# Own orders for the slots behind the last scores, and rows and first weights ahead of the other weights

## The edit

The common loop of slots ends with the last scores (`range(0, NU)`), and the steps behind it are written out for each engine. In the first layer, `scale2` of the last three units goes from GpSimd to VectorE. SyncE's order of loads at both handovers is new. In the second layer, TensorE makes the last unit's output after the first product of tile 0, and the rows are turned in bank 2.

```diff
-        mG, mX, mY = bank[0:6], bank[6], bank[7]
+        mG, mX, mY = bank[0:6], (bank[6], bank[2]), bank[7]
...
-                sp.wait_ge(s["st_mm"], ME * NU * (L + 1))
-                first_weights(0, 0)
-                sp.wait_ge(s["pv_mm"], NU * (L + 1))
-                experts(L, EARLY[L], EXP[L])
...
+                if L == 0:
+                    sp.wait_ge(s["st_mm"], ME * NU)
+                    first_weights(0, 0)
+                    sp.wait_ge(s["pv_mm"], NU)
+                    experts(0, EARLY[0], E0)
+                    sp.wait_ge(s["pad_done"], 16 * (E0 + 2 * E1))
+                    rows_there()
+                    load(0, 0)
+                    sp.wait_ge(s["tabled0"], 1)
+                else:
 
                     sp.wait_ge(s["fb_added"], UB)
                     sp.dma_start(out[:, 0:TB, :], X[:, 0:TB, :]).then_inc(s["stored"], 16)
+                    rows_there()
+                    load(0, 0)
+                    sp.wait_ge(s["tabled1"], 1)
+                    load(1, 1)
+                    sp.wait_ge(s["st_mm"], ME * 2 * NU)
+                    first_weights(0, 0)
+                    first_weights(1, 1)
+                    sp.wait_ge(s["resid"], 2 * NT - UT)
+                    sp.dma_start(out[:, TB:NT - UT, :], X[:, TB:NT - UT, :]).then_inc(s["stored"], 16)
+                    sp.wait_ge(s["pv_mm"], 2 * NU)
+                    experts(1, EARLY[1], EARLY[1] + 1)
                     sp.wait_ge(s["resid"], 2 * NT)
-                    sp.dma_start(out[:, TB:NT, :], X[:, TB:NT, :]).then_inc(s["stored"], 16)
-                sp.wait_ge(s[f"tabled{L}"], 1)
+                    sp.dma_start(out[:, NT - UT:NT, :], X[:, NT - UT:NT, :]).then_inc(s["stored"], 16)
+                    experts(1, EARLY[1] + 1, E1)
 
                 def step(i, u, prev, nxt):
-                    if nxt:
+                    if nxt and not (L == 1 and isinstance(i, int) and i == 0):
                         load(i + 1, 1 - u)
                         first_weights(i + 1, 1 - u)
...
-            sp.wait_ge(s["cnt_mm"], 1)
             ffn(0)
...
-                    if g_ is not None:
+                    if g_ is not None and k < NU:
                         scale2(g_)
...
@@ TensorE, layer 0, behind the common slots @@
+                    norm2_turned(last - 3)
+                    maxima_turned(last)
+                    weigh(last - 1, 0)
+                    scores_turned(last, 0)
+                    gates(last - 3)
...
+                    output(last - 1, 1)
+                    scores_turned(last, 6)
+                    norm2_turned(last - 2)
+                    scores_turned(last, 7)
+                    scores_turned(last, 8)
+                    gates(last - 2)
+                    scores_turned(last, 9)
+                    prefix(last - 2)
+                    norm2_turned(last - 1)
+                    weigh(last, 0)
+                    gates(last - 1)
+                    weigh(last, 1)
+                    prefix(last - 1)
+                    output(last, 0)
+                    output(last, 1)
+                    norm2_turned(last)
+                    gates(last)
+                    prefix(last)
...
@@ TensorE, experts of layer 1 @@
                     first(i, u)
+                    if L == 1 and isinstance(i, int) and i == 0:
+
+                        last_output()
+                        pe.wait_ge(s["resid"], 2 * NT)
...
-            attention(1)
-            pe.wait_ge(s["resid"], 2 * NT)
-            ffn(1)
+            last_output = attention(1)
+
+            pe.wait_ge(s["exped"], ME * 2 * NU)
+            ffn(1, last_output)
...
@@ VectorE @@
+                def scale2(u):
+                    U = NU * L + u
+                    dv.wait_ge(s["rstds"], nth_norm(L, u + 3))
+
+                    dv.wait_ge(s[f"scattered{U % 2}"], 64 * (U // 2))
+                    dv.wait_ge(s["x2T_mm"], U - 1)
+                    for x in range(UT):
+                        inc(v.tensor_scalar(xn2[:, U % 2, x], X[:, UT * u + x], mv[:, 1, x, 0:1], rstd[:, 1, x:x + 1],
+                                            ALU.subtract, ALU.mult), "xn2s")
```

More of the change, by code:

```diff
@@ L405, in first_weights, with rows_there @@
                                  ).then_inc(s[f"fw_in{u}"], 16)
-                sp.wait_ge(s["st_mm"], ME * NU * (L + 1))
-                first_weights(0, 0)
-                sp.wait_ge(s["pv_mm"], NU * (L + 1))
-                experts(L, EARLY[L], EXP[L])
[L412 to L417, removed]
+                def rows_there():
+                    for par in range(2):
+                        sp.wait_ge(s[f"scattered{par}"], 16 * UT * 2 * scatters(L, par))
+                    sp.wait_ge(s[f"led{L}"], 1)
                 def load(i, u):
@@ L424, in load @@
                     sp.dma_start(xt[:, u, :], xs[L][bass.ds(r, P), :]).then_inc(s[f"xt_in{u}"], 16)
-                load(0, 0)
-                if L == 1:
+                if L == 0:
[8 more added lines that the diff above has]
+                else:
                     sp.wait_ge(s["fb_added"], UB)
                     sp.dma_start(out[:, 0:TB, :], X[:, 0:TB, :]).then_inc(s["stored"], 16)
+                    rows_there()
[9 more added lines that the diff above has]
+                    experts(1, EARLY[1], EARLY[1] + 1)
                     sp.wait_ge(s["resid"], 2 * NT)
-                    sp.dma_start(out[:, TB:NT, :], X[:, TB:NT, :]).then_inc(s["stored"], 16)
-                sp.wait_ge(s[f"tabled{L}"], 1)
+                    sp.dma_start(out[:, NT - UT:NT, :], X[:, NT - UT:NT, :]).then_inc(s["stored"], 16)
+                    experts(1, EARLY[1] + 1, E1)
                 def step(i, u, prev, nxt):
-                    if nxt:
+                    if nxt and not (L == 1 and isinstance(i, int) and i == 0):
                         load(i + 1, 1 - u)
@@ L474, in _ @@
             ffn(1)
-            sp.wait_ge(s["stored"], 32)
+            sp.wait_ge(s["stored"], 48)
             results_out(sp, 1)
@@ L707, in ffn1 @@
                 gp.wait_ge(s["tabled1"], 1)
-                gp.wait_ge(s["stored"], 32)
+                gp.wait_ge(s["stored"], 48)
                 def step(i, u, prev, nxt):
@@ L958, in attention @@
                 pe.wait_ge(s["kblked"], (L * NB + 1) * ROUNDS)
-                for k in range(0, LAST):
+                for k in range(0, NU):
                     n, a, e, p = (unit_at(k, lag) for lag in (-1, 0, 1, 2))
@@ L1027, in attention @@
                         on(a, scores, 15)
+                last = NU - 1
+                if L == 0:
+                    norm2_turned(last - 3)
[3 more added lines that the diff above has]
+                    gates(last - 3)
+                    scores_turned(last, 1)
+                    scores_turned(last, 2)
+                    weigh(last - 1, 1)
+                    scores_turned(last, 3)
+                    prefix(last - 3)
+                    scores_turned(last, 4)
+                    output(last - 1, 0)
+                    scores_turned(last, 5)
+                    output(last - 1, 1)
[16 more added lines that the diff above has]
+                    prefix(last)
+                else:
+                    maxima_turned(last)
+                    weigh(last - 1, 0)
+                    scores_turned(last, 0)
+                    scores_turned(last, 1)
+                    scores_turned(last, 2)
+                    weigh(last - 1, 1)
+                    scores_turned(last, 3)
+                    scores_turned(last, 4)
+                    output(last - 1, 0)
+                    scores_turned(last, 5)
+                    scores_turned(last, 6)
+                    output(last - 1, 1)
+                    scores_turned(last, 7)
+                    scores_turned(last, 8)
+                    scores_turned(last, 9)
+                    weigh(last, 0)
+                    weigh(last, 1)
                 if L == 0:
@@ L1030, in attention, with last_output, ffn @@
                     t.matmul(bD[:, 0:E0], ones[:], cum[:, NT], start=True, stop=True).then_inc(s["cnt_mm"], 1)
-            def ffn(L):
+                def last_output():
+                    output(last, 0)
+                    output(last, 1)
+                return last_output
+            def ffn(L, last_output=None):
                 E, nk = EXP[L], (K0, K1)[L]
@@ L1047, in turn_x @@
                     for k in range(KC):
-                        m = transpose(mX[:, k * P:(k + 1) * P], xt[:, u, k * P:(k + 1) * P])
+                        m = transpose(mX[L][:, k * P:(k + 1) * P], xt[:, u, k * P:(k + 1) * P])
                     m.then_inc(s["xtT_mm"], 1)
@@ L1243, in attention @@
                         on(e, exponent, 9)
+                last = NU - 1
+                if L == 0:
+                    x2T_out(last - 3)
+                    m_out(last)
+                    exponent(last, 0)
+                    rstd_of(NU)
+                    exponent(last, 1)
```

(106 more changed lines are left out.)

## What the kernel has to compute

```python
x = x + xattn_0(layernorm(x), ctx)          # 16 heads, softmax over 154 keys
h = layernorm(x)
scores = sigmoid(h @ gate.T + bias)         # 9 experts
top, sel = top_k(scores, 2)
cw = one_hot(sel) * (top / sum(top))
x = x + sum(cw[:, e] * ((silu(h @ w1[e].T) * (h @ w3[e].T)) @ w2[e].T) for e in range(9))   # hidden 704
x = x + xattn_1(layernorm(x), ctx)          # causal mask
h = layernorm(x)[first 1024 rows]           # 8 experts, hidden 1024, choices given as an input
x = x + scatter_add(gelu(h @ u1[e]) @ u2[e] * weight) + bias
```

## The kernel as it stood

| | before |
|---|---|
| time, median of 3 | 989.99 us (987.61 to 991.4) |
| profiled execution | 987.18 us, span 985.7 us |
| TensorE matmul busy | 834.0 us (85%) |
| VectorE, ScalarE, GpSimd busy | 314.7, 290.0, 309.5 us |
| mean granted TensorE clock | 0.916 |
| DMA | 155.88 MB, mean 158 GB/s |

### Profiler output for the unedited kernel

One profiled execution on the slowest core, in us unless ns is written; L12 is line 12 of the kernel. 1 busy time (PEld: TensorE's weight loads), 2 busy tenths in 40 slices (PEclk: granted clock), 3 DMA queues, 4 the chain that ended last, 5 costly groups with the idle time before them and its releaser, 6 DMA issues. The chain is left out here.

```text
span 985.7 us, 18146 instructions
## 1 busy us (share of the span) xinstructions
PE 834.0 (85%) x6382; PEld 698.5 (71%) x6383; DVE 314.7 (32%) x905; ACT 290.0 (29%) x582; POOL 309.5 (31%) x354
## 2 busy tenths in 40 slices
PE   5388988884399999999999973889998729999996
PEld 3255666653399889999999952576775429999995
DVE  4265556723231111122121213566756100000000
ACT  2154645441021111212122120056554502222120
POOL 4442355344103220000000025846863002223232
PEclk9578999995599999999999995789999969999999
DMA  7523233011767776665666623634322186666661
GB/s 250 186 83 78 55 96 99 31 44 50 307 224 201 206 212 233 230 217 207 216 233 231 230 81 102 210 84 124 113 88 75 65 337 203 169 198 171 175 191 22
DMA packets 58348, 155.88 MB, mean 158 GB/s; under 512 B 9265, under 2 KB 43057, under 8 KB 48817
## 3 DMA queue, kind: packets, MB, share of 16 engines
q1 hardware_dynamic: 47968, 136.29, 41.7%
q0 software_dynamic: 10320, 18.79, 7.2%
HBM read 127.77 MB, written 27.29 MB: 157 GB/s over the span
## 5 line engine op out<-in xcount | busy, mean ns | idle before, releaser
L1062 PE MATMUL bank<-xtT,arena 128*128 128x128 f32 x2256 | 265.2, 277 | 0.0
L1062 PEld LDWEIGHTS bank<-xtT,arena 128*128 128x128 f32 x2256 | 260.2, 194 | 0.1
L1071 PE MATMUL last<-arena,hidT 128*128 (+1 forms) x848 | 193.7, 379 | 1.5 <-DVE xy L1683 0.8
L1071 PEld LDWEIGHTS last<-arena,hidT 128*128 128x128 f32 x848 | 156.3, 190 | 20.9 <-issue 2.3
L1460 DVE TENSOR_REDUCE nmax<-bank 128x2 f32<-128x308 f32 x256 | 113.0, 472 | 122.3 <-PE bank L831 96.5
L831 PE MATMUL bank<-fast 96*128 96x308 f32 x256 | 95.6, 396 | 38.1 <-DMA fast<-queries 21.2
L688 POOL DMA_DIRECT2D ffn<-xy x40 | 22.0, 549 | 289.9 <-DVE xy L1680 289.9
L1162 ACT ACTIVATE arena<-bank 128x512 f32<-128x512 f32 x160 | 92.7, 596 | 64.4 <-PE bank L866 50.9
L831 PEld LDWEIGHTS bank<-fast 96*128 96x128 f32 x256 | 49.7, 203 | 64.4 <-issue 42.6
L1255 ACT COPY xtT<-weighed 128x256 f32<-128x256 f32 x63 | 23.5, 372 | 191.7 <-PE weighed L733 191.6
L1668 DVE TENSOR_TENSOR hidT<-arena,bank 128x512 f32<-128x512 f32 x40 | 27.5, 688 | 147.1 <-PE bank L1062 147.0
(11 more groups left out here) (201 smaller groups left out, 1001.1 us busy)
## 6 DMA issues: line engine op xcount, KB each, us to landing
arena<-in_w SPq DMA_DIRECT2D x40, 1408.0 KB, 6.0
arena<-in_u SPq DMA_DIRECT2D x31, 1024.0 KB, 4.9
fast<-queries SPq DMA_DIRECT2D x48, 256.0 KB, 3.9
queries<-arena SPq DMA_DIRECT2D x32, 256.0 KB, 2.1
xy<-rows SPq DMA_DIRECT2D x63, 128.0 KB, 4.9
arena<-in_w SPq DMA_DIRECT2D x9, 768.0 KB, 10.7
ffn<-xy POOLq DMA_DIRECT2D x40, 128.0 KB, 3.6
rows<-xtT SPq DMA_DIRECT2D x17, 128.0 KB, 5.6
```

Source lines behind the costliest of these rows:

```text
L1062: m = t.matmul(dst, w[:, k, n * P:(n + 1) * P], xtT[:, u, k, :], start=k == 0, stop=k == KC - 1)
L1071: m = t.matmul(mY[:, 0:D], hidT[:, u, c * P:(c + 1) * P], arena[:, bass.ds(e * SW[L] + c * D, D)], start=c == 0, stop=c == nk - 1)
```

## Expected

It took chains of waits, and behind them a queue of weights, to bound the attention-to-experts handover, not arithmetic or bandwidth as such. 990 less 13 (first layer) less 2 (second) gave 975, rounded to 974.5 us, range 966 to 983.

## On the chip

Run time went down by 1.5%.

The changed kernel took 973.95 us (median of 4 runs, 971.45 to 976.88) against 988.8 us for the kernel before on the same chip (4 runs): a ratio of 0.9853, 95% interval 0.9815 to 0.9892, or 14.5 us gained (10.7 to 18.3). The profiled execution took 975.75 us, span 974.3.

What follows compares the result with a forecast made beforehand.

Steps and rivals of the forecast that it cites:

- The main cause: First handover from attention to experts: over 5 MB of expert weights, issued only behind the token count, queue before the rows.
- the first term: First layer, last scatter's issue to first tile: 12.2 us, estimated 5 without the queue of weights, a gain of 7.
- The second term: First layer, last units' routing: rescaling on VectorE and routing under exponentials bring the count forward 6 to 10 us; 2 taken back.
- The gain side: First layer, before the count: rescaling on VectorE and earlier units' routing under the last exponentials, count 6 to 10 us earlier.
- The side taken back: First layer, before the count: 2 us lost to delayed scatters of the middle units and a last weighing held in TensorE's order.
- The mechanism named for that loss: First layer: early weights delay the middle units' scatters; TensorE's order holds the last weighing behind the previous unit's turning; 2 us.
- The third term: Second layer's handover: the stall moves by one tile, to the third tile's rows, and mostly stays; gain 2 us, between 0 and 6.

Runs made afterwards that it cites:

- a second job: The changed kernel itself, unaltered, run once more against the kernel before in another job: 977.52 us (5 runs), ratio 0.9853 (0.9830 to 0.9876).
- Three more kernels: Changed kernel with the first layer's weights late again (ratio 0.9936), with the second layer's part undone (0.9901), with the third tile ahead of four experts (0.9863).

## Afterwards

### Why the prediction was right in its sum, and where its terms were off

**What it said.** 974.5 us, from 990 less 13 at the first handover and less 2 at the second. Measured: 973.95 us against 988.8, and in a second job a ratio of 0.9853 again. The main cause was right, two of the three terms were too large, and the close agreement of the sum is in part luck.

**The main cause, and the first term.** The gain comes mostly from one thing: the first layer's expert weights, over 5 MB, used to be issued behind the count of tokens, so that the last scatters had to share the DMA engines with them and the first tile's rows stood behind them. They now go out while the attention still runs. The prediction gave this 7 us, by an estimate of 5 us from the last scatter's issue to the first tile, which measured 4.7. From the count to the first turned tile 18.43 us became 10.90, so 7.5. With this part alone added to the kernel before the stretch was 10.81 us and the kernel took 980.35 us against 990.61, ratio 0.9899 (0.9858 to 0.9940); with this part alone taken out of the changed kernel the stretch was 18.26 us and the gain fell to 6.3 us. The Trainium skill, in "DMA: Bandwidth & Descriptors", section "Queues, rings and completion order", says that each DMA engine consumes the descriptors of one queue in ring order and takes turns between queues packet by packet. The traces fit both halves: rows from SyncE's own queue needed 5.80 us from issue to the turned tile behind the weights and 2.14 without them; scatters from GpSimd's queue, beside the same weights, let the loads follow after 6.43 us instead of 2.55. One sentence of the prediction was off here: that bandwidth as such does not bound the handover. While the weights passed it did (246 to 258 us: DMA share 0.91 and 1.01, 319 and 419 GB/s); the gain comes from moving these bytes under attention, where a share of 1.00 stood at 228 to 234 us with TensorE busy for 2.76 of the 6 us.

**The second term, the tail of the first layer: the step that was mis-sized.** The prediction said that the count would come 6 to 10 us earlier through the rescaling on VectorE and the earlier units' routing under the last exponentials, and took 2 us back. The gain side was there: from the last unit's residual sum (where VectorE adds the attention's last output to the rows) to the count 18.7 us (225.51 to 244.21) became 9.3 (231.71 to 240.98). No run takes the rescaling on VectorE and the new order of the routing apart, so what each of them brought is not shown. The side taken back was three times too small: that residual sum itself came 6.7 us later, 35.9 instead of 29.2 us behind the last turning of the score maxima, a point up to which the change leaves the waits as they were. Net 2.8 us in this pair; over all traces the count stands 47.9 and 46.7 us behind that point with the old orders and 42.6 to 45.1 with the new ones, so 1.5 to 5.3, on average 3.7, where the prediction had 6. About half of the loss is the place of the last weighing in TensorE's order, behind the turning of the unit before: it started 4.4 us later, and with it moved ahead the 4.4 us came back, with 3.0 us at the last output, 3.5 at the count and 2 to 3 us in the time (0.9822 against 0.9853, intervals 0.9801 to 0.9843 and 0.9830 to 0.9876). Some 2 us are the clock: the two halves of the last output took 2.04 and 2.07 us at half clock here (1.10 and 1.74 in the kernel before), and in a second trace of the changed kernel, where they took 1.10 and 1.13, the residual sum stood at 33.8 us instead of 35.9. The gates and prefix sums of the unit before still stand ahead of the last output; no run moves them, so their share is not shown.

**The mechanism named for that loss was half wrong.** The prediction blamed early weights that delay the scatters, with TensorE's order behind them. TensorE's order was right. The scatters held nothing up: the last rescaling started at 233.19, at once behind the reciprocal deviations (rstd) that it needs (232.95 + 0.20):

```profile
232.95 0.20 ACT L1202 ACTIVATE rstd<-rstd 128x2 f32<-128x2 f32 x1
...
233.19 0.74 DVE L1625 TENSOR_SCALAR arena<-X,mv,rstd 128x256 f32<-128x256 f32 x2 [0.60 <-ACT rstd L1202]
```

In the kernel with nothing but the early weights added the count came no later than before (46.7 against 47.9 us behind the last maxima), and with the new orders it stood at 42.59 with late weights and at 42.57 with early ones, each with the last output at full clock. The rescaling of the unit before waited for VectorE's own order: its rstd was there at 210.25, and it ran at 215.33, directly behind the routing of the unit before that.

**The third term, the second layer.** The prediction said that the stall would move by one tile and mostly stay, for 2 us, between 0 and 6. It moved, and 0.65 us came of it in the pair of traces (36.97 to 36.32 us from the first weights' issue to the second product; 0.5 to 1.3, on average 0.9, over the traces with and without the part). Where it read that the first rows landed 15.76 us after their issue, the line (792.13) is that of the second tile's rows; the first tile's were issued at 789.24 and turned at 802.83, 13.6 us later. The forecast did not hang on that. The cause is as forecast: four experts, 4 MB, were issued ahead of the third tile's rows, and TensorE idled 15.5 us. With the third tile's rows issued ahead of them it idled 3.7 us there and the first tile's second product came 11 us earlier; but TensorE then idled 4.90 us for the fourth tile, and one tile later 4.0 of the 11 us remained.

**The sum.** The prediction took 7, 6 and 2 us off, 15 in all, and put 975 down as 974.5. By the traces the parts are 7.5 + 3.7 + 0.9 = 12.1 us: the first term was 0.5 us too small, the second 2.3 and the third 1.1 too large. By the times the gain was 14.5 us (10.7 to 18.3) and, measured again, 14.6 (12.3 to 16.9). So 12.1 us is inside the first interval, 0.2 us below the second, and 2.4 to 2.5 short of both values; without this rest the sum would have been some 3 us too hopeful, and that it hit within 1 us is luck. Up to 1.6 us of the rest may belong to the second term, whose traces run from 1.5 to 5.3 us, mostly with the clock. The other stretches that the change touches show none of it: from the last maxima of the second layer to the last turned scores it took 13.5 us in all eight traces, with the old order and the new, and from the second product to the end 168.8 us before and after. The stretches that it leaves alone differ by up to 8.2 us (191.3 to 199.5, up to the first layer's last maxima) and 4.2 us (503.7 to 507.9, from the first tile to the second layer's last maxima) from one trace to the next, and one trace of each kernel does not tell scatter from effect there. How much of the rest is such scatter stays open. With the second layer's part undone the kernel took 980.81 us, ratio 0.9901 (0.9862 to 0.9940), 4.8 us worse than the change by the values and within their joint uncertainty; its trace shows under 1 us of that.

### What to carry to other kernels

A small load that the next stage starts with is as late as the bytes issued ahead of it in its queue (here 2.1 us from issue to use with the queue empty, 11.7 us behind 4 MB): look for large loads whose buffers have been free for a while, and issue them as soon as the last reader is done, not at the next convenient wait. Reordering only the queue mostly moves such a stall (of 11 us gained at one tile 4 were left at the next) unless the bytes also fit under work that is already there. And when steps of several units are written out by hand for an engine that works in order, place the last unit's longest chain first: a short step ahead of it that waits on another engine holds up the chain (4.4 us at its start here).

### What the runs showed of the hardware that I had not expected

The granted clock made most of a difference of 2.6 us in one handover between two executions of the same kernel. Windows of the first trace of the changed kernel and of its repeat (window, length, PE busy, PEld, DVE, ACT, POOL, PEclk, DMA share, GB/s), one fence each:

```profile
216.00:222.00 6.00, 5.88 (x68) 3.24 (x76) 0.15 (x2) 0.59 (x1) 3.85 (x4) 0.69 0.40 166
222.00:228.00 6.00, 4.25 (x55) 2.63 (x40) 2.90 (x18) 1.23 (x2) 0.12 (x1) 0.88 0.45 138
228.00:234.00 6.00, 2.76 (x7) 1.19 (x5) 2.46 (x8) 0.50 (x2) 3.73 (x4) 0.50 1.00 378
```

```profile
216.00:222.00 6.00, 4.07 (x36) 2.36 (x40) 1.57 (x8) 0.59 (x1) 2.38 (x3) 0.50 0.71 268
222.00:228.00 6.00, 5.52 (x88) 3.19 (x80) 1.67 (x13) 0.93 (x2) 1.46 (x2) 0.98 0.12 50
228.00:234.00 6.00, 2.24 (x8) 1.36 (x8) 3.08 (x12) 0.79 (x3) 2.88 (x3) 1.00 1.00 360
```

At 228 to 234 us the first is at 0.50 (1.2 GHz) and the second at 1.00 (2.4 GHz), though TensorE was about as little busy in both (2.76 and 2.24 of 6 us). In the window before it had been busy 4.25 us in the first and 5.52 in the second; the second execution is 2.9 us behind at this place, so that the windows do not hold quite the same work. The two halves of the last output in the second trace:

```profile
229.26 1.10 PE L919 MATMUL last<-pack,arena 128*128 128x256 f32 x4 [1.74 <-DVE sel L1674]
230.88 1.13 PE L919 MATMUL last<-pack,arena 128*128 128x256 f32 x4 [0.51 <-DVE X L1601]
```

They took 2.04 and 2.07 us in the first, and the turning behind them 1.12 against 0.66, together 2.3 us; the count came 45.14 and 42.57 us behind the last maxima. Three more kernels have this order up to the count, and they fall the same way: with output halves of 2.04 and 2.07 us the count stood at 45.08, with halves of 1.10 and 1.13 at 42.57 and 42.59. The Trainium skill, in "TensorE: Matmul & The Clock Gate", section "What's actually happening", says that the number of matmuls at the slow clock at a kernel's start differs between runs of the same kernel. These two traces show such a difference in the middle of a kernel. So a difference of a few microseconds in a stretch with a half-idle TensorE is no evidence for a cause before the clock of both traces has been compared.
